# A third pair of PSUM banks for the units of an edge loop, and every chunk's products two units later

## The chip, the cores and the metric

The kernel runs on one core of one Trainium2 chip. The metric is the device time of one execution in microseconds (us), lower is better. Five engines matter: TensorE (PE in the profile, with PEld for its weight loads), VectorE (DVE), ScalarE (ACT), GpSimd (POOL) and SyncE (SP, which issues transfers).

## The reference, cut to what matters

A graph of 12,500 nodes (64 features each) and 400,000 edges, sorted by destination. Two layers share the edges:

```python
# layer 0: a weight per edge and kernel k, from 3 edge attributes
gauss = exp(sum(-0.5 * (attr - mu)**2 / (eps + sigma**2)))          # E x 3
summed = segment_sum(einsum(x[src] @ g, gauss), dst)                 # per destination
x = layernorm(x + silu(summed / cnt + x @ root_w + bias + x))
# layer 1: two mean aggregations over the same edges
h = relu(x @ W_self1 + mean(x[src] -> dst) @ W_neigh1 + b1)
x = layernorm(x + h @ W_self2 + mean(h[src] -> dst) @ W_neigh2 + b2)
```

## The kernel before, in words

The kernel first sorts out indices and tables. Then comes the edge loop, which the change touches; then layer 0's dense part; and last the two mean aggregations of layer 1, done as dense matmuls with a matrix of edge counts that the edge loop has left in DRAM.

The edge loop goes over 98 edge tiles of 4096 edges (32 batches of 128). It does two jobs for each tile.

**Chunks (layer 0).** A tile has 4 chunks of 8 batches. GpSimd gathers the source rows of every batch by an indirect transfer (line 481), so 32 of them for a tile. ScalarE scales each batch by its three edge weights (`rows`, line 525: one call does 2 batches, 6 instructions, so 4 calls make a chunk) into `wgath`, which has room for two chunks. VectorE builds one-hots of the destinations (`prepare`, lines 1184 and 1190) and TensorE multiplies one-hots by `wgath` into the PSUM bank `sums` (`chunk`, line 718, the "products" of a chunk). A chunk whose edges reach into a second tile of destinations is done in two passes (more for a third tile); VectorE adds `sums` to the accumulator after each (`add_sums`, line 1119). One-hots have one buffer, so the next pass's wait for TensorE to have read them.

**Units (count matrix).** A tile has 16 units, four to a chunk. For a unit VectorE builds one-hots (`ones_at`, lines 1134 and 1136: 1 + 2 instructions for each of two windows), up to four units ahead of TensorE; TensorE multiplies them into a pair of PSUM banks (`unit`, line 732, 4 matmuls), and ScalarE copies the pair to SBUF (line 553; it is called the unit's copy below). Tiles 0 to 3 use loops of variable length (`first_tile`), tiles 4 to 15 two pairs of one-hots for each window (so twice the VectorE work a unit), and tiles 16 to 97 one pair (the "light" tiles).

**Leftovers (`listed`).** Edges that the fixed one-hots of tile t do not cover are done in tile t+1, after its second unit (after its first where there are two pairs): VectorE waits for all units of t, builds the one-hots (1124, 1127), TensorE multiplies (681, 689), VectorE adds the result to the counts (1253), takes a maximum (1217) and a new base (1212). The two engines alternate, so neither can run ahead there. SyncE then writes the tile's counts to DRAM (line 371) and loads tables and indices for later tiles.

There is no scheduler: each engine works through its own list in the order written, and semaphores hold it back. TensorE's order in a tile is: products of chunk 0 (issued at the end of the tile before), units 0 to 3 (with `listed` after unit 1), products of chunk 1, units 4 to 7, and so on. VectorE follows the same order. ScalarE's list for the four copies of a chunk's units, with the rows of the chunk after it, is: rows, rows, copy, rows, copy, rows, copy, copy. Units alternate between two pairs of banks, `pw[0]` and `pw[1]`, so a unit waits for the copy of the unit two before it (`a_evac`). The banks of `pw[2]` are `sums` and the bank of `listed`; `pw[3]` is unused in this loop.

Of the kernel before, what the change touches and what calls it, by code (L numbers as in the profile page):

```python
# [13 lines left out]
P = 128  # L14
# [6 lines left out]
NT = 98  # L21
# [31 lines left out]
def gnn_kernel(nc, x, src, dst, attr, g, mu, sigma, root_w, bias, w_self1, w_neigh1, b1,  # L53
# [18 lines left out]
    with ExitStack() as ctx:  # L72
# [122 lines left out]
        pb = [pw[i // 2][:, i % 2, :] for i in range(8)]  # L195
        sums = pb[4]
# [291 lines left out]
        def _(act):  # L488
# [40 lines left out]
            def windows(i, s, last):  # L529
                act.wait_ge(a_st[s], 16 * i + 1)  # L530
                act.sem_inc(s_tick[2], 1)
                for u in range(U):
                    ahead = u < U - 1 or not last
                    s2, u2 = (s, u + 1) if u < U - 1 else (1 - s, 0)
                    i2 = i if (u < U - 1 or s == 0) else i + 1
                    if ahead:

                        act.wait_ge(a_chunk, 2 * U * i + (U * s + u + 1))
                        act.sem_inc(s_tick[2], 1)
                        if u2 == 0:  # L540
                            act.wait_ge(a_col, 64 * i2 + (32 * s2 + 33))
                            act.sem_inc(s_tick[2], 1)
                        act.wait_ge(a_g[s2][u2], 16 * CB * (i2 + 1))
                        act.sem_inc(s_tick[2], 1)
                    if ahead:
                        for v in range(2):
                            rows(s2, u2, v)
                    for jj in range(4):
                        j = 4 * u + jj
                        if ahead and 1 <= jj <= 2:  # L550
                            rows(s2, u2, jj + 1)
                        act.wait_ge(a_used, 2 * NU * i + (s * NU + j + RU + 1))
                        act.copy(stage[:, s, :, j * 2 * W:(j + 1) * 2 * W].rearrange("p h (w n) -> p w h n", w=2),  # L553
                                 pw[j % 2][:, :, 0:CW].rearrange("p w (h n) -> p w h n", n=W)).then_inc(a_evac, 1)
# [61 lines left out]
        def _(pe):  # L616
# [105 lines left out]

            def unit(t, n, pairs_w):

                g = t * NU + (n + 1)
                pe.wait_ge(a_evac, g)
                pe.wait_ge(a_pair, g)
                for w in range(2):
                    for p in range(pairs_w):
                        r = ((2 * n + w) * pairs_w + p) % (2 * RU)  # L730
                        for b in range(2):
                            ins = pe.matmul(pw[n % 2][:, w, 0:CW], lo1h[:, r, :, b], comp[:, r, b, :],  # L732
                                            start=(p == b == 0), stop=(p == pairs_w - 1 and b == 1))
                            if n % (NU // U) == 0 and w == p == b == 0:
                                ins.then_inc(a_chunk, 1)
# [5 lines left out]
            def first_tile(t):  # L741

                s = pe.snap(t % 2, min_val=0, max_val=1)
                for u in range(U):
                    if u:
                        chunk(t, s, u)
                    if u % 2 == 0:
                        pe.load(many_w, tab[0:1, bass.ds(s * TW_ + (T_X + u // 2 * LW), LW)])
                    for n in range(u * NU // U, (u + 1) * NU // U):
                        pe.wait_ge(a_evac, t * NU + (n + 1))  # L750
                        pe.sem_inc(s_tick[0], 1)
                        for w in range(2):
                            pairs(pw[n % 2][:, w, :], part_of(many_w[(2 * n + w) % LW], 1, PK, NB // 2), lambda q: q % (2 * RU),
                                  a_chunk if n % (NU // U) == 0 and w == 0 else None)
                        pe.matmul(pw[n % 2][:, 1, 0:1], zero[:, 0:P], zero[:, 0:1], start=False, stop=False,
                                  skip_group_check=True).then_inc(a_used, 1)
                pe.sem_inc(a_list, 1)
                chunk(t + 1, next_of(t), 0)
# [9 lines left out]
            def tile_counts(t, pairs_w, late=True, last=False):  # L768
                for u in range(U):
                    if u:  # L770
                        chunk(t, None, u)
                    for n in range(u * NU // U, (u + 1) * NU // U):
                        unit(t, n, pairs_w)
                        if late and n == 2 // pairs_w - 1:

                            listed(next_of(t) if not isinstance(t, int) else 1 - t % 2)
                pe.reg_mov(xw, words[T_X - T_TILES])
                pe.reg_mov(xn, words[T_XT - T_TILES])
                if not last:
                    chunk(t + 1, next_of(t) if not isinstance(t, int) else 1 - t % 2, 0)  # L780

            chunk(0, 0, 0)
# [7 lines left out]
            tile_counts(NT - 1, 1, last=True)  # L790
# [96 lines left out]
        def _(dve):  # L887
# [332 lines left out]
            def first_tile(t):  # L1220

                s = slot_of(t)
                base_of(t)
                for u in range(U):
# [7 lines left out]
                    if u < U - 1:  # L1232
                        prepare(t, s, u + 1)
                    else:
                        prepare(t + 1, slot_of(t + 1), 0)
# [22 lines left out]
            def tile_counts(t, pairs_w, late=True, last=False):  # L1258
                s = slot_of(t)
                at_hand(t, pairs_w)  # L1260
                if not late:
                    base_of(t)
                for u in range(U):
# [15 lines left out]
                    if u < U - 1:  # L1279
                        prepare(t, s, u + 1)  # L1280
# [3 lines left out]
                if not last:  # L1284
                    prepare(t + 1, slot_of(t + 1), 0)

            prepare(0, 0, 0)
# [12 lines left out]
            tile_counts(NT - 1, 1, last=True)  # L1300
# [214 lines left out]
```

## Time and profile before

| | |
|---|---|
| time, median of 3 runs | 7516.43 us (7511.72 to 7524.36) |
| the profiled execution: its time, its span | 7518.19 us, 7516.0 us |
| span to about 450 us | indices, tables |
| about 450 to 5450 us | edge loop; its light tiles from 1712 us on |
| 5450 to 5830 us | layer 0 dense, normalisation |
| 5830 us to the end | layer 1 |
| busy: PE, DVE, ACT, POOL | 72%, 60%, 49%, 43% |

Busy shares are averages over stages that have different limits. In a timeline row the columns are the start in us, the duration in us, the engine, line and operation with operands, how many instructions are merged in the row, and in brackets the idle time before it with what ended it. Ends of matmuls are modelled; two rows can overlap.

### The profile page before, as it was taken

To read this page: it belongs to the slowest core of one execution; us is meant where nothing else is said; L and a number is where in the kernel's file an instruction comes from. 1 tells how busy PE (TensorE), PEld (TensorE's weight loads), DVE (VectorE), ACT (ScalarE), POOL (GpSimd) and SP (SyncE) were. 2 spreads that over 40 slices of the span, in tenths; PEclk is the share of its full clock that TensorE was granted. 3 is DMA by queue.
4 is the path that set the end of the run, shared out by engine and by line. 5 is a ranking of instruction groups with operands and counts; after the bars stand their busy time and mean duration, and the time that the engine had idled before them with its cause. 6 is when DMAs were issued, how large, how long until landed. Compare 5 with 4: busy or idle time off the path is not lost.

```text
span 7516.0 us, 156702 instructions
## 1 busy us (share of the span) xinstructions
PE 5409.6 (72%) x36926; PEld 4190.6 (56%) x36927; DVE 4529.0 (60%) x16594; ACT 3646.0 (49%) x11389; POOL 3251.4 (43%) x3146
## 2 busy tenths in 40 slices
PE   1566666665677676767676676766644899999999
PEld 1223434333455454544545455554433899999999
DVE  4676888877777777777777776777733222222222
ACT  3223555556777777777777776777601000000000
POOL 4022455555677777777677766666300000000000
PEclk5556799987888888888888988888855999999999
DMA  2001122222233333322222222222210999999998
GB/s 73 30 25 43 50 71 70 70 69 89 92 94 94 100 103 94 94 93 93 92 92 93 93 92 91 92 91 80 77 35 10 358 382 381 380 368 385 385 387 342
DMA packets 267886, 1080.99 MB, mean 144 GB/s; under 512 B 152902, under 2 KB 153926, under 8 KB 204102
## 3 DMA queue, kind: packets, MB, share of 16 engines
q1 hardware_dynamic: 152502, 968.66, 33.3%
q0 software_dynamic: 100352, 102.96, 7.0%
q10 hardware_dynamic: 14902, 8.11, 0.5%
q14 instruction: 107, 0.88, 0.0%
q8 instruction: 23, 0.38, 0.0%
HBM read 751.67 MB, written 327.81 MB: 144 GB/s over the span
## 4 chain that ended last, share of the span: by engine, by line
PE 47%; DVE 16%; ACT 15%; issue 13%; DVEq 7%; DMA 2%; ACTq 0%; SPq 0%
PE pw L858 21%; PE pw L718 14%; ACT rE L525 10%; PE pw L732 6%; DVE rE L1136 5%; ACT rB L553 3%; PE pw L689 3%; DVE rE L1134 2%; DVE rE L1127 2%; PE pw L829 1%; DVEq L1124 1%; DVE rE L1190 1%; DVEq L1269 1%; DVEq L1136 1%; DVE rB L1253 1%
## 5 line engine op out<-in xcount | busy, mean ns | idle before, releaser
L481 POOL DMA_INDIRECT rE<-in_x,idx x3136 | 3249.2, 1036 | 2110.2 <-issue 967.8
L525 ACT ACTIVATE rE<-rE,cols 128x64 f32<-128x64 f32 x9408 | 2376.7, 342 | 9.4 <-DMA tab<-tab_d 9.4
L732 PE MATMUL pw<-rE 128*128 128x396 f16 x6784 | 1461.4, 354 | 947.6 <-DVE rE L1136 562.2
L553 ACT CAST rB<-pw 128x792 bf16<-128x792 f32 x1568 | 1247.9, 812 | 1778.1 <-PE pw L732 1318.7
L718 PE MATMUL pw<-rE 128*128 128x193 f32 x7824 | 1757.7, 388 | 485.9 <-ACT rE L525 277.5
L718 PEld LDWEIGHTS pw<-rE 128*128 128x128 f32 x7824 | 1615.0, 232 | 677.0 <-issue 371.3
L1136 DVE TENSOR_SCALAR rE<-iperm,gr 128x392 f16<-128x392 f16 x6784 | 1856.9, 314 | 0.0
L732 PEld LDWEIGHTS pw<-rE 128*128 128x128 f16 x6784 | 619.7, 101 | 1681.5 <-ACT rB L553 746.9
L1134 DVE TENSOR_TENSOR rE<-iota,lr 128x256 f16<-128x256 f16 x3392 | 955.4, 282 | 85.6 <-DVE wbase L1212 52.2
L858 PE MATMUL pw<-rB,rA 128*128 128x192 bf16 x9604 | 810.4, 246 | 7.6 <-DMA rA<-count 7.6
L858 PE MATMUL pw<-rE,rA 128*128 128x192 bf16 x9604 | 810.3, 246 | 0.1
L858 PEld LDWEIGHTS pw<-rB,rA 128*128 128x128 bf16 x9604 | 790.4, 98 | 9.1 <-DMA rA<-count 7.7
L858 PEld LDWEIGHTS pw<-rE,rA 128*128 128x128 bf16 x9604 | 790.2, 98 | 1.7
L591 ACT COPY gcol<-pw 128x128 f32<-128x128 f32 x196 | 52.2, 266 | 1522.2 <-PE pw L866 1521.2
L1190 DVE TENSOR_TENSOR rE<-iota,local 128x512 f32<-128x512 f32 x978 | 671.9, 687 | 16.8
L689 PE MATMUL pw<-rE 128*128 x1122 | 403.4, 460 | 246.5 <-DVE rE L1127 237.7
L1184 DVE TENSOR_SCALAR local<-cols,tile 128x8 f32 (+1 forms) x489 | 130.5, 267 | 708.6 <-PE pw L718 479.8
L1127 DVE TENSOR_SCALAR rE<-iperm,gcol,wbase 128x392 f16 x1058 | 366.3, 388 | 6.3
L689 PEld LDWEIGHTS pw<-rE 128*128 x1122 | 108.9, 102 | 461.6 <-issue 427.4
L1451 DVE TENSOR_TENSOR gcol<-pw,bias_t 128x64 f32<-128x64 f32 x98 | 22.0, 225 | 564.7 <-PE pw L871 564.6
L1465 DVE TENSOR_TENSOR gcol<-pw,bias_t 128x64 f32<-128x64 f32 x98 | 22.0, 225 | 500.7 <-PE pw L871 500.7
L1124 DVE TENSOR_TENSOR rE<-iota,locol 128x256 f16 x561 | 192.0, 342 | 196.6 <-issue 111.6
(229 smaller groups left out, 1930.1 us busy)
## 6 DMA issues: line engine op xcount, KB each, us to landing
rA<-count SPq DMA_DIRECT2D x392, 1568.0 KB, 8.4
count<-rB SPq DMA_DIRECT2D x98, 3136.0 KB
rE<-in_x,idx POOLq DMA_INDIRECT x3136, 2.5
cols<-cols_d SPq DMA_DIRECT2D x98, 64.0 KB
cols_d<-rA SPq DMA_DIRECT2D x3, 1568.0 KB, 7.1
rA<-in_edge_attr ACTq DMA_DIRECT2D x1, 4608.0 KB
out<-gcol ACTq DMA_DIRECT2D x97, 32.0 KB, 6.2
rE<-in_x SPq DMA_DIRECT2D x24, 128.0 KB, 2.2
```

The source lines that it names most:

```text
L481: pool.indirect_dma_start(out=gath[:, s, u * CB + b, :], out_offset=None, in_=x, in_offset=bass.IndirectOffsetOnAxis(ap=idx[:, s, u * CB + ...
L525: ins = act.activation(wgath[:, u % 2, b, k * D:(k + 1) * D], gath[:, s, bb, :], ACT.Copy, scale=cols[:, s, 1 + k, bb:bb + 1])
L553: act.copy(stage[:, s, :, j * 2 * W:(j + 1) * 2 * W].rearrange("p h (w n) -> p w h n", w=2), pw[j % 2][:, :, 0:CW].rearrange("p w (h n) -> ...
L689: ins = pe.matmul(bank[:, 0:CW], lo1h[:, bass.ds(r, 1), :, b].rearrange("p o c -> p (o c)"), comp[:, bass.ds(r, 1), b, :].rearrange("p o c ...
L718: ins = pe.matmul(sums[:, 0:AW], onehot[:, bb, :], wgath[:, u % 2, bb, :], start=(bb == 0), stop=(bb == CB - 1))
L732: ins = pe.matmul(pw[n % 2][:, w, 0:CW], lo1h[:, r, :, b], comp[:, r, b, :], start=(p == b == 0), stop=(p == pairs_w - 1 and b == 1))
L858: ins = pe.matmul(pb[s][:, 0:TW], ring[:, s, hi, :], table[:, hi].rearrange("p c d -> p (c d)"), start=False, stop=False, skip_group_check ...
L1124: V.tensor_tensor(lo1h[:, r] if one else lo1h[:, bass.ds(r, 1)].rearrange("p o c b -> p (o c) b"), iota_2[:], locol[:, bass.ds(b, 2)][:, N ...
L1127: ins = V.tensor_scalar(comp[:, r, h, 0:GW] if one else comp[:, bass.ds(r, 1), h, 0:GW].rearrange("p o c -> p (o c)"), iperm[:], gcol[:, b ...
L1134: V.tensor_tensor(lo1h[:, r], iota_2[:], lr[:, None, bass.ds(at, 2)].broadcast_to([P, P, 2]), ALU.is_equal)
L1136: ins = V.tensor_scalar(comp[:, r, h, 0:GW], iperm[:], float(GW * j), gr[:, bass.ds(at + h, 1)], ALU.add, ALU.is_equal)
L1190: V.tensor_tensor(onehot[:, lo:hi, :], iota[:, None, :].broadcast_to([P, CB // 2, P]), local[:, lo:hi, None].broadcast_to([P, CB // 2, P]) ...
```

## The change

Three edits come together. First, units rotate over three pairs of banks, `pu = [pw[0], pw[1], pw[3]]`, so a unit waits for the copy of the unit three before it; since 16 is not a multiple of 3, unit 15 of one tile and unit 0 of the next share `pw[0]`, and unit 0 waits for the copy of unit 15. Second, a chunk's one-hots and products come after the second of its own four units, not before the first: chunk 0 of a tile thus comes after `listed`. Third, ScalarE does a quarter of the next chunk's rows behind each copy. `prepare` loses its load of table words, which is now `words_of` at the start of a tile, and the signal `a_chunk` moves to the third unit of a chunk.

```diff
+        pu = [pw[0], pw[1], pw[3]]
...
-                    if ahead:
-                        for v in range(2):
-                            rows(s2, u2, v)
                     for jj in range(4):
                         j = 4 * u + jj
-                        if ahead and 1 <= jj <= 2:
-                            rows(s2, u2, jj + 1)
                         act.wait_ge(a_used, 2 * NU * i + (s * NU + j + RU + 1))
                         act.copy(stage[:, s, :, j * 2 * W:(j + 1) * 2 * W].rearrange("p h (w n) -> p w h n", w=2),
-                                 pw[j % 2][:, :, 0:CW].rearrange("p w (h n) -> p w h n", n=W)).then_inc(a_evac, 1)
+                                 pu[j % 3][:, :, 0:CW].rearrange("p w (h n) -> p w h n", n=W)).then_inc(a_evac, 1)
+                        if ahead:
+                            rows(s2, u2, jj)
...
+            def evacuated(t, n):
+
+                if n == 0:
+                    pe.wait_ge(a_evac, t * NU + 2)
+                elif n >= 3:
+                    pe.wait_ge(a_evac, t * NU + n)
+
             def unit(t, n, pairs_w):
 
-                g = t * NU + (n + 1)
-                pe.wait_ge(a_evac, g)
-                pe.wait_ge(a_pair, g)
+                evacuated(t, n)
+                pe.wait_ge(a_pair, t * NU + (n + 1))
...
-            def tile_counts(t, pairs_w, late=True, last=False):
+            def tile_counts(t, pairs_w, late=True):
+                s = pe.snap(t % 2, min_val=0, max_val=1) if not isinstance(t, int) else t % 2
                 for u in range(U):
-                    if u:
-                        chunk(t, None, u)
                     for n in range(u * NU // U, (u + 1) * NU // U):
                         unit(t, n, pairs_w)
                         if late and n == 2 // pairs_w - 1:
 
                             listed(next_of(t) if not isinstance(t, int) else 1 - t % 2)
+                        if n % (NU // U) == 1:
+                            chunk(t, s, u)
...
-            chunk(0, 0, 0)
...
+            def words_of(t, s):
+                dve.wait_ge(a_col, t * 32 + 33)
+                dve.sem_inc(s_tick[3], 1)
+                dve.load(words, tab[0:1, bass.ds(s * TW_, T_X + 2)])
+
             def prepare(t, s, u):
 
-                if u == 0:
-                    dve.wait_ge(a_col, t * 32 + 33)
-                    dve.sem_inc(s_tick[3], 1)
-                    dve.load(words, tab[0:1, bass.ds(s * TW_, T_X + 2)])
...
                             base_of(t)
-                    if u < U - 1:
-                        prepare(t, s, u + 1)
+                        if n % (NU // U) == 1:
+                            prepare(t, s, u)
```

`first_tile` is changed in the same way on TensorE and VectorE, and the products of chunk 0 of tile 0, which stood ahead of the loop, go into it.

## Rows read from the trace of the kernel before

**Rows 1.** Busy time by stretch: two-pair and earlier tiles, light tiles, layer 1.

```profile
600.00:1650.00 1050.00, 669.99 (x3096) 398.38 (x3096) 842.81 (x3290) 550.91 (x1715) 498.28 (x480) 0.83 0.20 64
1712.00:5450.00 3738.00, 2589.75 (x12001) 1840.55 (x12001) 2709.33 (x10173) 2781.29 (x8910) 2570.91 (x2496) 0.87 0.29 92
5830.00:7516.00 1686.00, 1657.89 (x19992) 1653.45 (x19992) 425.94 (x1765) 81.00 (x294) 0.00 (x0) 0.99 0.97 375
```

**Rows 2.** Groups of instructions in the light tiles, 1712 to 5450 us.

```profile
L481 POOL DMA_INDIRECT rE<-in_x,idx x2496 | 2570.9, 1030 | 1092.7 <-issue 732.8 <-DMA idx<-idx_d 266.0 <-ACT rE L525 93.9
L525 ACT ACTIVATE rE<-rE,cols 128x64 f32<-128x64 f32 x7632 | 1928.9, 343 | 0.0
L718 PE MATMUL pw<-rE 128*128 128x193 f32 x6608 | 1481.3, 387 | 390.9 <-ACT rE L525 250.9 <-DVE rA L1119 117.7 <-DVE rE L1190 22.1
L553 ACT CAST rB<-pw 128x792 bf16<-128x792 f32 x1278 | 1011.4, 811 | 968.4 <-PE pw L732 967.9
```

**Rows 3.** Waits in the light tiles: total, times, longest.

```profile
PE pw L732 <- ACT rB L553: 364.9, 477, 1.3
PE pw L732 <- DVE rE L1136: 335.2, 131, 4.3
```

**Rows 4.** Timeline of ScalarE in a light tile.

```profile
4071.72 1.52 ACT L553 CAST rB<-pw 128x792 bf16<-128x792 f32 x2
4073.13 2.98 ACT L525 ACTIVATE rE<-rE,cols 128x64 f32<-128x64 f32 x12
4076.06 0.82 ACT L553 CAST rB<-pw 128x792 bf16<-128x792 f32 x1
...
4081.77 2.98 ACT L525 ACTIVATE rE<-rE,cols 128x64 f32<-128x64 f32 x12
4090.09 0.82 ACT L553 CAST rB<-pw 128x792 bf16<-128x792 f32 x1 [5.33 <-PE pw L732]
```

**Rows 5.** Timeline of TensorE in the same stretch.

```profile
4072.46 2.89 PE L718 MATMUL pw<-rE 128*128 128x193 f32 x16 [1.18 <-ACT rE L525]
4075.19 1.51 PE L732 MATMUL pw<-rE 128*128 128x396 f16 x8
4076.93 0.85 PE L732 MATMUL pw<-rE 128*128 128x396 f16 x4 [0.24 <-ACT rB L553]
4079.07 0.85 PE L732 MATMUL pw<-rE 128*128 128x396 f16 x4 [1.29 <-ACT rB L553]
4081.07 4.56 PE L718 MATMUL pw<-rE 128*128 128x193 f32 x16 [1.15 <-ACT rE L525]
4086.49 2.89 PE L718 MATMUL pw<-rE 128*128 128x193 f32 x16 [0.85 <-DVE rA L1119]
...
4095.11 4.56 PE L718 MATMUL pw<-rE 128*128 128x193 f32 x16 [1.16 <-DVE rE L1190]
```

**Rows 6.** Timeline of TensorE over a light tile's first units, chunk 0 in one pass.

```profile
4188.96 2.89 PE L718 MATMUL pw<-rE 128*128 128x193 f32 x16 [1.16 <-DVE rE L1190]
...
4194.02 0.51 PE L689 MATMUL pw<-rE 128*128 x2 [0.73 <-DVE rE L1127]
4198.43 2.81 PE L732 MATMUL pw<-rE 128*128 128x396 f16 x8 [3.90 <-DVE rE L1136]
4201.24 2.89 PE L718 MATMUL pw<-rE 128*128 128x193 f32 x16
```

**Rows 7.** Timeline of VectorE in the same place.

```profile
4196.84 0.29 DVE L1134 TENSOR_TENSOR rE<-iota,lr 128x256 f16<-128x256 f16 x1 [0.57 <-DVE wbase L1212]
...
4199.53 0.42 DVE L1184 TENSOR_SCALAR local<-cols,tile 128x8 f32 x1
4199.99 0.69 DVE L1190 TENSOR_TENSOR rE<-iota,local 128x512 f32<-128x512 f32 x1
```

**Rows 8.** Timeline of TensorE, another tile, chunk 0 in two passes.

```profile
4139.97 4.46 PE L718 MATMUL pw<-rE 128*128 128x193 f32 x16 [1.40 <-ACT rE L525]
...
4158.39 1.97 PE L718 MATMUL pw<-rE 128*128 128x193 f32 x5
```

**Rows 9.** Timeline of VectorE at the end of a tile of two pairs.

```profile
1503.31 0.23 DVE L1184 TENSOR_SCALAR local<-cols,tile 128x8 f32 x1 [4.00 <-issue]
...
1507.29 0.18 DVE L1205 COPY lr<-locol 128x80 bf16 x1 [2.15 <-issue]
```

More of the change, by code:

```diff
@@ L731, in unit @@
                         for b in range(2):
-                            ins = pe.matmul(pw[n % 2][:, w, 0:CW], lo1h[:, r, :, b], comp[:, r, b, :],
+                            ins = pe.matmul(pu[n % 3][:, w, 0:CW], lo1h[:, r, :, b], comp[:, r, b, :],
                                             start=(p == b == 0), stop=(p == pairs_w - 1 and b == 1))
-                            if n % (NU // U) == 0 and w == p == b == 0:
+                            if n % (NU // U) == 2 and w == p == b == 0:
                                 ins.then_inc(a_chunk, 1)
@@ L743, in first_tile @@
                 s = pe.snap(t % 2, min_val=0, max_val=1)
+                pe.wait_ge(a_col, 32 * t + 33)
+                pe.sem_inc(s_tick[0], 1)
                 for u in range(U):
-                    if u:
-                        chunk(t, s, u)
                     if u % 2 == 0:
@@ L749, in first_tile @@
                     for n in range(u * NU // U, (u + 1) * NU // U):
-                        pe.wait_ge(a_evac, t * NU + (n + 1))
+                        evacuated(t, n)
                         pe.sem_inc(s_tick[0], 1)
                         for w in range(2):
-                            pairs(pw[n % 2][:, w, :], part_of(many_w[(2 * n + w) % LW], 1, PK, NB // 2), lambda q: q % (2 * RU),
-                                  a_chunk if n % (NU // U) == 0 and w == 0 else None)
-                        pe.matmul(pw[n % 2][:, 1, 0:1], zero[:, 0:P], zero[:, 0:1], start=False, stop=False,
+                            pairs(pu[n % 3][:, w, :], part_of(many_w[(2 * n + w) % LW], 1, PK, NB // 2), lambda q: q % (2 * RU),
+                                  a_chunk if n % (NU // U) == 2 and w == 0 else None)
+                        pe.matmul(pu[n % 3][:, 1, 0:1], zero[:, 0:P], zero[:, 0:1], start=False, stop=False,
                                   skip_group_check=True).then_inc(a_used, 1)
+                        if n % (NU // U) == 1:
+                            chunk(t, s, u)
                 pe.sem_inc(a_list, 1)
-                chunk(t + 1, next_of(t), 0)
             def listed(s):
@@ L776, in tile_counts @@
                             listed(next_of(t) if not isinstance(t, int) else 1 - t % 2)
+                        if n % (NU // U) == 1:
+                            chunk(t, s, u)
                 pe.reg_mov(xw, words[T_X - T_TILES])
                 pe.reg_mov(xn, words[T_XT - T_TILES])
-                if not last:
-                    chunk(t + 1, next_of(t) if not isinstance(t, int) else 1 - t % 2, 0)
-            chunk(0, 0, 0)
             with pe.Fori(0, DT, 1) as i:
@@ L789, in _ @@
                 tile_counts(i + T4, 1)
-            tile_counts(NT - 1, 1, last=True)
+            tile_counts(NT - 1, 1)
             listed((NT - 1) % 2)
@@ L1231, in first_tile @@
                                      wbase[:, 2 * n + w:2 * n + w + 1], 0, lambda q: q % (2 * RU))
[L1232 to L1235 removed]
+                        if n % (NU // U) == 1:
+                            prepare(t, s, u)
                 dve.wait_ge(a_evac, t * NU + (NU + 2))
@@ L1256, in listed, with tile_counts @@
                 bound_of(t, s)
-            def tile_counts(t, pairs_w, late=True, last=False):
+            def tile_counts(t, pairs_w, late=True):
                 s = slot_of(t)
+                words_of(t, s)
                 at_hand(t, pairs_w)
@@ L1278, in tile_counts @@
                             base_of(t)
-                    if u < U - 1:
-                        prepare(t, s, u + 1)
+                        if n % (NU // U) == 1:
+                            prepare(t, s, u)
                 for k in range(2):
@@ L1283, in tile_counts @@
                 dve.reg_mov(xn, words[T_XT])
-                if not last:
-                    prepare(t + 1, slot_of(t + 1), 0)
-            prepare(0, 0, 0)
             with dve.Fori(0, DT, 1) as i:
@@ L1299, in _ @@
                 tile_counts(i + T4, 1)
-            tile_counts(NT - 1, 1, last=True)
+            tile_counts(NT - 1, 1)
             listed(NT - 1, (NT - 1) % 2)
```

2 lines of the change are left out of this document (1 added, 1 removed).

## The prediction, made before the changed kernel ran

> **What bounds the kernel now.** I read the busy time by stretch first. Layer 1 runs TensorE at 98% and the change does not touch it [rows 1]. The light tiles, 82 of them in 3738 us, 45.6 us each, fill no engine: PE 69%, DVE 72%, ACT 74% [rows 1]. So a chain of waits sets their pace. The tiles before them are VectorE's (843 of 1050 us busy) [rows 1].
>
> The timelines show the light chain. Call S the start of a chunk's products. ScalarE's cycle is four copies and four calls of rows. The two copies at 4071.72 start 4.34 us before the copy at 4076.06, and 1.41 of that are the copies, so a call of rows costs about 1.45 and a copy 0.70; four of each are 8.6 us [rows 4]. That is also the distance between the products at 4072.46 and 4081.07, 8.61 [rows 5]. In such a stretch ScalarE never idles.
>
> The chain through TensorE is as long. From S: 2.73 until the chunk's first unit starts, 0.75 for the unit (half of the 1.51 for two), 0.13 until its copy starts [rows 5], then copy, rows, copy, rows (4.3), then about 0.65 from the last row to the next S: 2.73 + 0.75 + 0.13 + 4.3 + 0.65 = 8.56. The two chains tie. When TensorE is late, ScalarE cannot go on: it stands at a copy with rows behind it. That happens in two cases. A second pass puts 3.7 to 5.4 us into the products, and the copy at 4090.09 waited 5.33 [rows 4, 5]. And products take 2.89 us or 4.56 [rows 5]: the same 16 matmuls, near 2.4 and near 1.2 GHz; the mean clock of the stretch was granted at 0.87 [rows 1]. All 6608 product matmuls are 413 passes and took 1481.3 us; at 2.89 each they would take 1194, so the low clock costs 288 us, 3.5 us a tile [rows 2].
>
> At a tile's head `listed` stops both engines. From its matmul (over at 4194.5) TensorE waits 3.90 us for VectorE; from S of chunk 0 to S of chunk 1 are 12.28 us, at high clock for the products [rows 6].
>
> **The change part by part.** *Third pair of banks.* Units waited for copies 477 times, 364.9 us in all [rows 3]. But the units that wait are the third and the fourth behind the products; the chain above goes through the first of them and ScalarE's list. The wait at 4079.07 ends 1.2 us before the next products, which waited for rows and not for it [rows 5]. Removed: nothing from the chain. VectorE may get a little further ahead, and is not on this chain. Gain 0; its other bound is all 364.9 us, a rival below.
>
> *Rows one behind each copy, products two units later.* In the new list the last two calls of rows for chunk u+1 stand behind the copies of units 4u+2 and 4u+3, and these units now come right behind the products of chunk u. The chain is products, unit, copy, rows, copy, rows, products: the same terms, 8.56. ScalarE's cover while the products run is copy, rows, copy, rows, 4.3 us; before it was copy, copy, rows, rows, also 4.3. So a late pass starves ScalarE as it does now. In the middle of a tile I take 0.
>
> *The tile's head.* Before, from S of chunk 3 to S of chunk 2 of the next tile: 8.61, 12.28, 8.61, together 29.5 (high clock) [rows 5, 6]. After, from S of chunk 3: unit 14 is done at 3.48, its copy and rows end at 5.75, the copy of unit 15 ends at 6.6. Unit 0 of the next tile shares its bank and waits for that; units 0 and 1 end at 8.15, the matmul of `listed` at 8.6 (VectorE's one-hots for it need unit 15 alone and are ready by about 6). Then VectorE: from the end of that matmul at 4194.53 to its next one-hot at 4196.84 are 2.3 us; then the local indices (0.3), the first half of the chunk's one-hots (0.6) and about 0.6 until the products, as at 4199.99 to 4201.24 (1.25) [rows 6, 7]. That gives S of chunk 0 at 12.4. Units 2 and 3 follow; S of chunk 1 at 12.4 + 8.56 = 20.95, of chunk 2 at 29.55. So before and after differ by 0.1 us: what the products gain by running beside VectorE's next one-hots goes back in the wait of unit 0 (2.1 us: without it `listed` would end with VectorE's one-hots), and in a whole round of ScalarE behind chunk 0. Term: +0.1 a tile.
>
> *Second passes.* 413 passes for 82 tiles are 1.04 second passes a tile [rows 2]. For chunk 0 one costs 18.42 − 12.28 = 6.1 us now (S at 4139.97 to 4158.39, against the head above), of which some 0.7 is slow products in the first [rows 6, 8], since the one-hots of units 0 and 1 stand behind it; after, they stand ahead of it and it costs some 3.7 to 5.4. For chunk 3 the table words and one-hots of units 0 and 1 will stand behind it and cost up to 0.7 more. With a quarter of the passes each, −0.4 + 0.2 = −0.2 a tile (bounds −0.4 to +0.2).
>
> *TensorE's clock.* Today idle time between two products comes in small pieces, 0.24, 1.29 and 1.15 us with a unit between [rows 5]. With three pairs the four units run in one burst: 2.73 + 4 × 0.75 = 5.75, then idle to 8.61 in one piece of 2.9 us. After today's pieces the products are sometimes fast (4072.46) and sometimes slow (4081.07) [rows 5]; after the 3.90 at the head two units took 2.81 where they take 1.51 [rows 5, 6]. 2.9 us lies between. Slow products cost 4.56 − 2.89 = 1.67, say 1.6, and they lie on the chain. Now they cost 3.5 a tile, about two of four chunks. After, chunk 0 is always slow (it stands behind the 3.9 of `listed`), and I take 7 in 10 for the other three: (1 + 2.1) × 1.6 = 4.95, so +1.45 a tile. Bounds: two of four slow, 3.2, −0.3; all four at 1.67, 6.7, +3.2.
>
> The Trainium skill ("TensorE: Matmul & The Clock Gate", A second HAM failure mode: psum-queue depth-cycling) describes a kernel that cycled through PSUM banks and whose engine idled briefly between groups so often that its clock went up and down, at a cost in throughput. The trace agrees with its products of 2.89 and 4.56.
>
> *Tiles 4 to 15.* VectorE sets the pace. At a tile's end it stands 4.00 us and 2.15 us with nothing to wait for, before `prepare` of chunk 0 and before the next tile's first copies [rows 9]; the words' load and the start of the tile are now one place. I take −1 us a tile, −12 (bounds 0 and −26). The wait for the copy of unit 15 hides behind VectorE's one-hots of two pairs for unit 0. *Start.* Units 0 and 1 of tile 0 no longer wait for chunk 0's products: −2. GpSimd: 32 gathers of 1030 + 294 ns are 42.4 us a tile [rows 2], under 45.6, so hidden; it becomes the floor if a tile gets under 42.4.
>
> **Sum.** Light tiles: 0.1 − 0.2 + 1.45 = 1.35 a tile, × 82 = +111. With −12 and −2: +97 us on the profiled execution's 7518.2, so 7615. The median shown is 1.8 us lower: **7613 us**. By the bounds: (0.1 − 0.4 − 0.3) × 82 − 26 − 2 = −77 and (0.1 + 0.2 + 3.2) × 82 = +287, so 7440 to 7803 for this case at its widest.
>
> **The rivals.** *A, forecast: the bursts cost clock.* Chance 0.56.
>
> *B, the clock stays as it is.* The burst's idle piece might count no more than today's three; then the clock term is 0 and the sum −0.1 × 82 − 14 = −22: 7494. For it: the sum of idle is equal. Against: the one long piece there is now, 3.90 us, is followed by slow units [rows 6]. With the bound −0.3 it is −47, with a clock term of +0.4 it is +11. Chance 0.22.
>
> *C, faster: the third pair feeds ScalarE through a second pass.* Place: a chunk in two passes. If TensorE had three uncopied units in hand when it starts them, ScalarE would have one copy and one call of rows more to do, 2.15 us of the 5.33 that it stood [rows 4]. Price: 2.15 × 1.04 × 82 = −183, 7333. It decides if TensorE gets more than two units ahead of ScalarE before the products; by the lists it has exactly two, since the products wait for rows that stand behind earlier copies. Chance 0.12.
>
> *D, the bank waits were the bound.* Then all of the 364.9 us could go [rows 3], but gathers hold a tile at 42.4 us: (45.6 − 42.4) × 82 = 262, so 7254. Against: the products' own waits are for rows [rows 5]. Chance 0.06. The Trainium skill ("Perfetto Trace Analysis", Optimizing Tensor Performance, Matmuls) says that independent groups should rotate through different banks so that the copy of one overlaps the next one's matmuls. The trace shows that overlap already with two pairs.
>
> *E, the head costs more.* Unit 0's wait plus a late load of words on VectorE, 4 us instead of 1 as at 1503 [rows 9], in half of the tiles on the chain: 1.5 × 82 = +123 on top of A, 7736. Chance 0.04.
>
> **How the numbers follow.** A change under 0.2% (15 us) is about what a measurement of this kernel cannot tell from none. A gives slower, but 0.05 of its 0.56 lie within 0.2% and 0.01 beyond, on the faster side; B is divided between faster (0.14) and the same (0.08); C and D are faster; E is slower. Faster 0.33, same 0.13, slower 0.54. The range leaves out D, half of C and the upper tail of A and E: 7340 to 7760. The likeliest case's own range is 7530 to 7740.
>
> **What would show it.** In the changed profile: waits of line 732 for copies nearly gone in the middle of tiles, yet products 8.6 us apart at high clock and about 10.2 at low, with one TensorE gap near 2.9 us ahead of them; a mean product matmul over 387 ns; a gap of about 1.5 us before unit 0, ended by a copy; about 3.8 us between `listed` and the products of chunk 0; ScalarE still waiting some 5 us at a second pass. Wrong if products come less than 8.5 us apart, if the mean product matmul is 387 ns or less, or if GpSimd's idle per gather goes to its 0.3 us of issue alone.

## The result, and the profile after

The changed kernel takes **7995.2 us** (median of 8 runs, 7991.5 to 7998.3) against 7514.1 before: ratio **1.064** (95% interval 1.063 to 1.065). The prediction said 7613 with a range up to 7760. The direction was right. The loss is five times the one forecast.

The page gives a span of 7991.9 us at a mean granted clock of 0.82 (0.85 before). Busy times by stretch, the same three stretches as [rows 1] (columns: window, its length, busy us of PE, PEld, DVE, ACT and POOL with instructions, granted clock, DMA share, GB/s):

```profile
600.00:1690.00 1090.00, 665.70 (x3080) 401.57 (x3079) 840.52 (x3276) 550.21 (x1716) 498.94 (x484) 0.81 0.19 61
1712.00:5928.00 4216.00, 2789.67 (x12119) 2140.78 (x12117) 2736.25 (x10267) 2800.11 (x9006) 2562.39 (x2521) 0.82 0.26 82
6300.00:7991.00 1691.00, 1657.69 (x19992) 1653.29 (x19992) 433.17 (x1767) 80.84 (x294) 0.00 (x0) 0.99 0.96 374
```

DVE, ACT and POOL did the work of before. VectorE takes one maximum for each tile (line 1217 before), called the tile's bound below. From tile 16's bound to tile 97's, 81 tiles, the light tiles took 4236.7 us, 434 more than before (3803.1), or 5.35 a tile. Tile 16's bound came 44 us later. Layer 1 is unchanged. The groups that answer to [rows 2], 1800 to 5900 us (columns as there):

```profile
L483 POOL DMA_INDIRECT rE<-in_x,idx x2476 | 2518.4, 1017 | 1498.6 <-issue 712.5 <-DMA idx<-idx_d 416.9 <-ACT rE L527 369.2
L527 ACT ACTIVATE rE<-rE,cols 128x64 f32<-128x64 f32 x7543 | 1942.8, 343 | 0.0
L717 PE MATMUL pw<-rE 128*128 128x193 f32 x6533 | 1727.4, 438 | 1054.9 <-ACT rE L527 644.5 <-DVE rA L1123 361.7 <-DMA tab<-tab_d 48.7
L550 ACT CAST rB<-pw 128x792 bf16<-128x792 f32 x1258 | 1014.1, 806 | 1365.3 <-PE pw L737 1364.4
```

A product matmul takes 438 ns for 387. The waits of TensorE in the same stretch (columns as in [rows 3]):

```profile
PE pw L717 <- ACT rE L527: 644.5, 235, 3.1
PE pw L717 <- DVE rA L1123: 361.7, 162, 4.3
PE pw L737 <- DVE rE L1140: 165.8, 134, 5.9
PE pw L737 <- ACT rB L550: 113.1, 47, 2.5
```

The waits of units for copies fell from 364.9 us to 113.1 as expected, and the 47 that are left stand at a tile's head. The products' waits for ScalarE's rows rose from 250.9 to 644.5. The timeline of TensorE over a head and the next chunk shows both (this answers to [rows 5, 6]):

```profile
3222.04 4.56 PE L717 MATMUL pw<-rE 128*128 128x193 f32 x16 [3.03 <-ACT rE L527]
3226.43 1.51 PE L737 MATMUL pw<-rE 128*128 128x396 f16 x8
3230.40 1.52 PE L737 MATMUL pw<-rE 128*128 128x396 f16 x8 [2.45 <-ACT rB L550]
3231.76 0.16 PE L680 MATMUL pw<-zero 128*128 128x1 bf16 x1
3231.78 0.50 PE L688 MATMUL pw<-rE 128*128 x2
3236.38 4.56 PE L717 MATMUL pw<-rE 128*128 128x193 f32 x16 [4.10 <-DVE rA L1123]
3240.78 2.86 PE L737 MATMUL pw<-rE 128*128 128x396 f16 x16
3246.66 4.56 PE L717 MATMUL pw<-rE 128*128 128x193 f32 x16 [3.03 <-ACT rE L527]
```

Read it from 3222.04, chunk 3. Products at low clock, units 14 and 15, 2.45 us of idle time for the copy of unit 15, units 0 and 1 and `listed`, 4.10 us for VectorE, chunk 0, four units in a burst, 3.03 us for rows, chunk 1. The burst is there as forecast. The distance from chunk 0 to chunk 1 is 10.28 us, which the prediction gave to slow products. But here every chunk is slow. ("Slow" is a pass at low clock, 4 us and more for 2.89.) The first pass of chunks 0, 1, 2 and 3 takes over 4 us in 80 of the 80 light tiles read. Before it was 69, 11, 11 and 66 of 79. The units behind the products are not slow: 4819 of the 5176 unit matmuls of the light tiles take 327 to 375 ns and most of the others some 540. So the clock is back at its high level in the burst at 3240.78, and low again behind the idle piece that follows.

ScalarE in the same place (answers to [rows 4]):

```profile
3233.75 0.80 ACT L550 CAST rB<-pw 128x792 bf16<-128x792 f32 x1
3234.45 1.55 ACT L527 ACTIVATE rE<-rE,cols 128x64 f32<-128x64 f32 x6
3241.65 0.82 ACT L550 CAST rB<-pw 128x792 bf16<-128x792 f32 x1 [5.65 <-PE pw L737]
3242.36 1.54 ACT L527 ACTIVATE rE<-rE,cols 128x64 f32<-128x64 f32 x6
```

ScalarE waits 5.65 us at the third copy of its list for the chunk, that of unit 2. That unit stands behind the products, and two calls of rows that chunk 1 needs stand behind the copy. Products, unit, copy, rows, copy, rows, products is one loop, and each step waits for the one before it.

### The profile page after: what moved, and what is told of

Its sections match the earlier page's. It is cut to its first block, busy times and chain, and to the rows that moved or that the text cites. A ratio compares the mean times of both kernels' runs of the same rounds, so it can differ in the third digit from the quotient of the medians.

```text
span 7991.9 us, 155222 instructions
## 1 busy us (share of the span) xinstructions
PE 5571.6 (70%) x36926; PEld 4477.8 (56%) x36927; DVE 4530.3 (57%) x16594; ACT 3634.7 (45%) x11389; POOL 3216.2 (40%) x3146
## 4 chain that ended last, share of the span: by engine, by line
PE 52%; ACT 14%; issue 13%; DVE 12%; DVEq 6%; DMA 2%; ACTq 0%; SPq 0%
PE pw L717 23%; PE pw L862 20%; ACT rE L527 9%; PE pw L737 5%; DVE rE L1140 4%; ACT rB L550 3%; PE pw L688 2%; DVE rE L1138 2%; DVE rE L1131 1%; DVEq L1173 1%; PE pw L833 1%; DVEq L1128 1%; DVE rA L1123 1%; DVE rB L1257 1%; DMA rE<-in_x 1%
## 5 line engine op out<-in xcount | busy, mean ns | idle before, releaser
L483 POOL DMA_INDIRECT rE<-in_x,idx x3136 | 3214.1, 1025 | 2598.8 <-issue 954.8
L717 PE MATMUL pw<-rE 128*128 128x193 f32 x7824 | 2033.3, 433 | 1127.5 <-ACT rE L527 675.9
L717 PEld LDWEIGHTS pw<-rE 128*128 128x128 f32 x7824 | 1865.1, 262 | 1321.6 <-issue 897.8
L527 ACT ACTIVATE rE<-rE,cols 128x64 f32<-128x64 f32 x9408 | 2421.7, 342 | 8.4 <-DMA tab<-tab_d 8.4
L550 ACT CAST rB<-pw 128x792 bf16<-128x792 f32 x1568 | 1266.7, 808 | 2268.8 <-PE pw L737 1796.9
L737 PE MATMUL pw<-rE 128*128 128x396 f16 x6784 | 1357.7, 347 | 571.3 <-DVE rE L1140 440.4
L737 PEld LDWEIGHTS pw<-rE 128*128 128x128 f16 x6784 | 655.3, 102 | 1186.1 <-DVE rE L1140 576.6
```

The lines of the kernel that those rows point to most:

```text
L483: pool.indirect_dma_start(out=gath[:, s, u * CB + b, :], out_offset=None, in_=x, in_offset=bass.IndirectOffsetOnAxis(ap=idx[:, s, u * CB + ...
L527: ins = act.activation(wgath[:, u % 2, b, k * D:(k + 1) * D], gath[:, s, bb, :], ACT.Copy, scale=cols[:, s, 1 + k, bb:bb + 1])
L717: ins = pe.matmul(sums[:, 0:AW], onehot[:, bb, :], wgath[:, u % 2, bb, :], start=(bb == 0), stop=(bb == CB - 1))
L737: ins = pe.matmul(pu[n % 3][:, w, 0:CW], lo1h[:, r, :, b], comp[:, r, b, :], start=(p == b == 0), stop=(p == pairs_w - 1 and b == 1))
```

## The experiments

All ratios are against the kernel before, run beside it on the same chip. The filler is a run of matmuls of zeros, 128x256, into a pair of banks that is free; it does no work of the kernel and changes no output:

```
def warm(bank, k):
    for _ in range(k):
        pe.matmul(bank[:, 0:2 * P], zero[:, 0:P], zero[:], start=True, stop=True, ...)
```

**1. How much is the clock?** In the changed kernel, in light tiles, 12 fillers ahead of every chunk's products, into the next unit's pair once that is copied:

```
 if n % (NU // U) == 1:
+    if pairs_w == 1:
+        evacuated(t, n + 1)
+        warm(pu[(n + 1) % 3][:, 0, :], 12)
     chunk(t, s, u)
```

> The changed kernel with filler on TensorE in the light tiles: 12 matmuls of 256 columns of zeros ahead of each chunk's products, into the bank of the next unit, where TensorE now idles 3.0 us (4.1 us at a tile's head). They add work and take no wait away. Theory 1 (the burst of four units leaves one long gap, the clock is granted at its low level for every first pass, 4.56 in place of 2.89 us, and that is on the chain): products fall to 2.89 us, the distance between them from 10.28 to about 8.6 us, some 6.5 us a light tile, x 82 = 530 us, so about 7460. Rival (the products are late for another reason and their length is only a symptom that nothing waits for): 7995 or some us more.

7542.3 us, ratio 1.003 (1.002 to 1.005). The product matmul came down to 345 ns, and only chunk 0 had slow first passes (34 of 80). The low clock costs this kernel 453 us or more; what it cost the kernel before is the next question.

**2. The same for the kernel before.** Fillers into the pair that it leaves free: 8 behind a chunk's third unit, 12 behind `listed`, 6 ahead of the products.

> The kernel before with filler on TensorE in the light tiles, into the unused pair of banks: 8 matmuls of 256 columns of zeros behind the third unit of a chunk, 6 ahead of a chunk's products, 12 behind the leftovers. Theory 1: all products take 2.89 us, 3.5 us a light tile less, x 82 = -288 us, but gathers hold a tile at 42.4 us, so about 7250. Rival (filler only delays the products): 7514 or slower.

**7287.8 us, ratio 0.970 (0.968 to 0.972)**, with all first passes fast but for 6 of 79 of chunk 0: the old kernel lost at least 226 us to the clock. It may be more, because GpSimd is close behind: it takes 1037 ns and 305 ns of issue for a gather, 42.9 us for the 32 of a tile, and the filled tiles took 44.1 (from tile 16's bound to tile 97's).

**3. New order with two pairs, and third pair alone.** The second is the kernel before with `pu[n % 3]` and the waits of `evacuated`, nothing else.

```
-        pu = [pw[0], pw[1], pw[3]]
+        pu = [pw[0], pw[1]]
...
-                evacuated(t, n)
+                pe.wait_ge(a_evac, t * NU + (n + 1))
```

> The changed kernel with only two pairs of banks, so that a unit waits for the copy of the unit two before it; chunks, rows and the rest as in the changed kernel. Theory 1: the idle time of TensorE is broken up again, the clock is as often low as in the kernel before, 3.4 us a light tile come back, x 82 = 280 us: about 7715. Rival (the new order of chunks and rows costs the time, the banks do not matter): 7995, or slower, since a wait is added.

> The kernel before with the third pair of banks alone; chunks and rows in the old order. Theory 1: the four units behind a chunk's products run in one burst, one gap near 2.9 us follows, every first pass is at the low clock: 3.4 us a light tile more, x 82 = +280 us, about 7795. Rival (order of chunks and rows): 7514, or a little faster since 365 us of waits for copies go.

Two pairs in the new order: 7891.4 us, ratio 1.050 (1.048 to 1.052). Third pair alone: 7603.4, ratio 1.011 (1.009 to 1.013). Both expectations gave the burst too much. It costs some 90 to 100 us in either order. With two pairs nearly all products were slow too (313 of 320 first passes), although the idle time ahead of them stood in the small pieces of [rows 5] (columns as there):

```profile
3235.96 4.45 PE L717 MATMUL pw<-rE 128*128 128x193 f32 x16 [4.10 <-DVE rA L1120]
3240.25 1.51 PE L734 MATMUL pw<-rE 128*128 128x396 f16 x8
3241.99 0.85 PE L734 MATMUL pw<-rE 128*128 128x396 f16 x4 [0.24 <-ACT rB L550]
3244.13 0.85 PE L734 MATMUL pw<-rE 128*128 128x396 f16 x4 [1.29 <-ACT rB L550]
3246.13 4.49 PE L717 MATMUL pw<-rE 128*128 128x193 f32 x16 [1.15 <-ACT rE L527]
```

So something in the order, not in the banks, costs 377 us.

**4. Is it chunk 0's place?** Chunk 0 now stands right behind the idle time after `listed`; before, units 2 and 3 stood there. Filler ahead of chunk 0 alone, ahead of chunks 1 to 3 alone, and ahead of chunk 0 alone with two pairs:

```
-    if pairs_w == 1:
+    if pairs_w == 1 and u == 0:     # the second kernel: u > 0
```

> The changed kernel with the filler of the first experiment ahead of chunk 0's products alone. Theory 1 (place: chunk 0 at low clock behind the idle time after `listed` starts the low clock, and each slow pass hands it on to the next chunk 10.28 us later): with chunk 0 fast, products 2 and 3 are mostly fast too, about three quarters of the 453 us that the filler ahead of all chunks gave come back, 7995 - 340 = 7655. Theory 2 (burst: each chunk's own idle piece of 2.9 us drops its clock): only chunk 0's own pass gains, 1.67 x 82 = 137, 7858.

> The changed kernel with the filler ahead of chunks 1, 2 and 3 alone. Both theories: these three are fast, chunk 0 slow, 7542 + 1.67 x 82 = 7680. Rival: the slow pass of chunk 0 also makes the copy and rows of the next chunk late and the filler cannot hide it, 7750 or more.

> The new order with two pairs (7891.4 us, nearly all products at low clock) and filler ahead of chunk 0 alone. Here the idle time ahead of a chunk is in small pieces as before the change. Theory 1 (place): chunk 0 slow behind the idle time after `listed` is what keeps chunks 1 to 3 slow, so with it fast chunks 1 and 2 are fast as in the kernel before: 7891 - 137 - 200 = 7555. Theory 2 (own idle time): only chunk 0 gains, 7891 - 137 = 7754.

Chunk 0 alone: 7872.9 us, ratio 1.048 (1.046 to 1.050). Chunks 1 to 3 alone: 7655.3, ratio 1.018 (1.017 to 1.020). The gains are 122 and 340 us, in sum 462, against 453 of both together. Chunk 0 was fast in 44 of 80 tiles, and in 39 of these 44 chunk 1 was slow all the same. My theory of the place falls for the changed kernel: with three pairs each chunk pays for the idle piece ahead of it, whatever the pass before was. With two pairs, 7720.3 us, ratio 1.028 (1.026 to 1.031), a gain of 171, between the expectations: slow first passes of chunks 0 to 3 went from nearly all to 29, 43, 60 and 64 of 80. Here a slow pass is handed on: chunk 1 was slow in 29 of 29 tiles behind a slow chunk 0, and in 14 of 51 behind a fast one. With small pieces the place does count, in part.

**5. Filler in the head too, and the third pair at equal clock.** The changed kernel with 12 more fillers behind unit 15; the kernel before with the third pair and as many fillers as in experiment 2, which now go into the next unit's pair once that is copied.

> The changed kernel with filler ahead of every chunk and, behind unit 15, in the idle 2.46 us before unit 0. Theory: units 0 and 1 and the matmul of `listed` now take 1.52 instead of 2.82 us, chunk 0 starts at 12.7 instead of 14.3 us behind chunk 3: 1.3 to 1.6 us a tile, 7542 - 120 = 7420. Rival: VectorE's side of the head is as late and nothing is gained, 7542.

> The kernel before with the third pair of banks and with filler in all its idle pieces. It shows what the third pair is worth at equal clock, against 7287.8 with two pairs. Theory: no unit's wait was on the chain, so nothing, 7280 to 7300. Rival: units run ahead of the copies and take some of the 364.9 us of waits for copies off, 7200 or less.

The first: 7494.5 us, ratio 0.997 (0.996 to 0.998), 48 us less than without the head's filler for the 120 that I expected. The second: 7297.4, ratio 0.971 (0.969 to 0.973), the same as with two pairs (0.968 to 0.972). At high clock the third pair gained nothing that can be seen: the chunks in the middle of a tile are 8.6 us apart with and without it. GpSimd is so near in both that a gain of more than some 90 us could not have shown; experiment 8 has the third pair where GpSimd is further off. The 89 us that it cost alone are clock: the first passes of a tile's four chunks sum to 16.4 us with it and 15.2 without, some 100 us in 80 tiles.

**6. What keeps the filled changed kernel 207 us above the filled kernel before?** Two candidates. VectorE loads its table words at a tile's start, and stands there. The first row is VectorE at such a place, the second TensorE at another tile's head, whose unit 0 waits for VectorE (experiment 5's first kernel; last column the idle time before):

```profile
2081.97 0.42 DVE L1221 COPY lr<-locol 128x40 bf16 x1 [4.27 <-issue]
```

```profile
2598.51 2.83 PE L737 MATMUL pw<-rE 128*128 128x396 f16 x8 [4.58 <-DVE rE L1151]
```

One kernel loads the words of the next tile ahead of chunk 3's one-hots (the few still needed are kept in registers of their own). The other deals the banks so that unit 0 takes unit 14's pair.

```
 if n % (NU // U) == 1:
+    if u == U - 1:
+        ...                               # words[9], [10], [T_CHUNK + 3] into kept
+        words_of(t + 1, slot_of(t + 1))
     prepare(t, s, u, now)
```

```
+bank = [n % 3 for n in range(NU - 2)] + [0, 2]
...
-    pu[n % 3][:, w, 0:CW]
+    pu[bank[n]][:, w, 0:CW]
```

> The changed kernel with filler in all idle pieces (7494.5 us), and with VectorE's load of the next tile's words moved ahead of chunk 3's one-hots, where VectorE waits for products anyway. Theory 1: the 1.2 to 4.7 us that VectorE stands at the start of a tile are that load; in some 8 of 25 tiles unit 0 waits for it, by 0.5 to 3.5 us, so 60 us come back: 7435. Theory 2: they are the jump back to the start of the tile's loop, wherever the load stands: 7495.

> The changed kernel with filler in all idle pieces (7494.5 us), and the banks dealt so that unit 0 of a tile takes the pair of unit 14 and not of unit 15. Theory: unit 0 starts 0.9 us earlier in the two thirds of the tiles where VectorE is not late, 50 us, 7445. Rival: `listed` waits for something else then and nothing is gained, 7495.

Words early: **7386.5 us**, ratio 0.983 (0.981 to 0.984), 108 us less. The stall went with the load; it is now ahead of the one-hots' local indices, and `lr` waits no more in the light tiles (the second row is the stall):

```profile
DVE local L1200 <- PE pw L717: 334.2, 113, 6.5
DVE local L1200 <- issue: 168.1, 60, 4.1
```

It is not free there. On the mean the head (start of chunk 3 to start of chunk 1) went from 26.6 to 25.1 us, but chunk 2 to chunk 3 from 9.56 to 10.07, most of it behind a chunk 2 in two passes. So the 108 us are some 124 from the head and 27 from the tiles ahead of the light ones, less some 41.

The other map: 7578.0 us, ratio 1.008 (1.007 to 1.010), 84 us slower. From chunk 3 to chunk 0 took 12.23 us for 12.71 (medians), but from chunk 2 to chunk 3 10.99 for 8.64: the filler ahead of chunk 3 goes into unit 12's pair and waits for its copy. That miss is of the filler's making and says little about the map.

**7. ScalarE's row order undone, all else as changed.**

```
+if ahead:
+    for v in range(2):
+        rows(s2, u2, v)
 for jj in range(4):
     j = 4 * u + jj
+    if ahead and 1 <= jj <= 2:
+        rows(s2, u2, jj + 1)
     ...
-        if ahead:
-            rows(s2, u2, jj)
```

> The changed kernel with ScalarE's rows in the order of before (two calls, copy, call, copy, call, copy, copy), all else as changed. By the prediction's chain the products then follow the unit that releases the rows by 2.9 + 4.3 + 0.65 us, two calls more than now: 10.6 us from chunk to chunk at high clock and 12.3 at low, so some 2 us x 3 x 82 = 490 more, 8485. If rows are not on the chain: 7995.

**7400.6 us, ratio 0.985 (0.983 to 0.987).** I expected 8485. Undoing this part takes 594 us off, and what is left of the change makes the kernel faster. TensorE and ScalarE in the middle of a tile of it:

```profile
3220.79 2.89 PE L719 MATMUL pw<-rE 128*128 128x193 f32 x16 [0.87 <-DVE rA L1125]
3223.52 2.49 PE L739 MATMUL pw<-rE 128*128 128x396 f16 x12
3226.49 0.85 PE L739 MATMUL pw<-rE 128*128 128x396 f16 x4 [0.48 <-DVE rE L1142]
3228.06 2.89 PE L719 MATMUL pw<-rE 128*128 128x193 f32 x16 [0.72 <-DVE rA L1125]
3230.78 2.49 PE L739 MATMUL pw<-rE 128*128 128x396 f16 x12
```

```profile
3225.82 2.98 ACT L527 ACTIVATE rE<-rE,cols 128x64 f32<-128x64 f32 x12
3228.69 0.80 ACT L554 CAST rB<-pw 128x792 bf16<-128x792 f32 x1
3229.39 1.55 ACT L527 ACTIVATE rE<-rE,cols 128x64 f32<-128x64 f32 x6
3230.83 0.81 ACT L554 CAST rB<-pw 128x792 bf16<-128x792 f32 x1
```

Chunks start 7.27 us apart. From 1800 to 5250 us the products wait for VectorE's sums and, 22 times, for table words by the trace's naming; never for rows. My expectation read `a_chunk` wrongly: the signal has one in hand from the start, so rows for chunk u+1 wait for the chunk before u, not for u. And the last call of rows for a chunk stands behind the copy of a unit that TensorE ran ahead of the previous chunk's products. So the loop through the products is cut. In the middle of the tile shown ScalarE does not stop; its idle time comes at the head in one piece, 8.33 us at this tile's and 10.30 at the next. The clock follows: chunks 1, 2 and 3 are slow in 0, 0 and 13 of 80 tiles, without any filler. The first passes sum to 14.0 us a tile for 18.5, which is some 360 of the 594 us.

**8. The four corners.** The place of the products alone (old row order, new place, two pairs), and the row order alone in the kernel before:

> Old row order, products at their new place, and two pairs of banks: the place of the products alone. Theory: with rows off the chain TensorE runs up to the copies, and with two pairs it waits for one copy more at each unit: 1.5 us a chunk, 7400 + 4 x 1.5 x 82 / 2 = 7650. Rival: the third pair is worth nothing here either, 7400.

> The kernel before with ScalarE's rows one behind each copy, nothing else. Revised theory: the last call of rows for a chunk now stands behind the copy of the unit directly ahead of the products, so from S of a chunk: 2.73 products, 0.75 first unit, 0.13, four copies and four calls of rows 8.6, 0.65 until the next S: 12.9 us instead of 8.6 to 9.4, at high clock, and 14.5 at low. 3.5 to 5 us for three or four chunks of 82 tiles: 900 to 1600 more, 8500 to 9100. If the row order cost only what it cost at the new place (472 us with two pairs): 7990.

| row order | products | pairs | us | ratio |
|---|---|---|---|---|
| ahead | old place | 2 | 7514 | 1 |
| ahead | new place | 2 | 7419.4 | 0.988 (0.986 to 0.990) |
| ahead | new place | 3 | 7400.6 | 0.985 (0.983 to 0.987) |
| behind each copy | old place | 2 | 9352.9 | 1.244 (1.242 to 1.246) |
| behind each copy | new place | 2 | 7891.4 | 1.050 (1.048 to 1.052) |
| behind each copy | new place | 3 | 7995.2 | 1.064 (1.063 to 1.065) |

The place of the products gains some 90 us, the row order loses 472 with two pairs and 594 with three. With the old row order and the new place the third pair is worth 19 us, within the intervals; the 7650 that I expected without it did not come. At the old place it loses 1839, since the last rows stand behind the copy of the unit directly ahead of the products. Two starts of chunks there are 14.69 us apart, at the low clock that the revised theory put at 14.5:

```profile
4024.38 4.64 PE L715 MATMUL pw<-rE 128*128 128x193 f32 x16 [5.44 <-ACT rE L525]
...
4039.07 5.51 PE L715 MATMUL pw<-rE 128*128 128x193 f32 x16 [5.49 <-ACT rE L525]
```

The total came out above its 8500 to 9100, at 9353.

**9. The best of it.** Old row order, new place, three pairs, with filler in the head's two idle pieces (18 and 20 fillers); with the words early; with both:

> The kernel with the old row order and the rest of the change (7400.6 us) and filler in the two long idle pieces of a tile's head, before unit 0 and before chunk 0. Theory: with rows ahead only the head is left at low clock (units 0 and 1 2.82 instead of 1.51 us, products of chunk 0 5.0 instead of 2.89), 3.3 us a tile, cut by what then waits for ScalarE's copies and by the 42.4 us that GpSimd's gathers take a tile where it now is 45.0: at most 81 x 2.6 = 210, say half, 7295. Rival: the head waits for ScalarE's copies and nothing is gained, 7400.

> The kernel with the old row order (7400.6 us) and VectorE's words loaded ahead of chunk 3's one-hots. Theory: as with the filler (where it gave 108 us) the late load delays unit 0 in a third of the tiles: 7300. Rival: here unit 0 waits for ScalarE's copies and not for VectorE, 7400.

> Both of the former on the kernel with the old row order. Theory: the gains add until the gathers of GpSimd set the pace (42.4 us a tile, 7190 in all): 7220. Rival: one wait hides behind the other, 7290.

Filler: 7275.4 us, 0.969 (0.967 to 0.971). Words: 7348.5, 0.978 (0.976 to 0.981). Both: **7259.6, 0.966 (0.964 to 0.968)**, faster than both kernels, by 249 us than the one before on the same chip and by 736 than the changed one. The gains do not add, most likely because GpSimd is the bound by then. In the kernel with filler it waits for little but its own issue:

```profile
L483 POOL DMA_INDIRECT rE<-in_x,idx x2464 | 2574.8, 1045 | 776.3 <-issue 737.5 <-ACT rE L527 31.4 <-DMA idx<-idx_d 7.3
```

1045 + 305 ns (737.5 us over its 2420 such waits), times 32, are 43.2 us a tile; the tiles took 43.5.

This kernel with filler also says what the row order costs when the clock is high: 7494.5 us with the rows behind each copy, 7275.4 with the old order, 219 us. And the new place of the products, worth some 90 us as the clock goes, shows only 12 with filler, third pair included (7275.4 for 7287.8), where GpSimd is near in both.

## Why the prediction was wrong, by its own steps

**The sum** had two terms that matter: the clock, +119 us, and everything else, −22. The runs measure both. Filled, the changed kernel loses 501 us of its time and the kernel before 226, so the clock's part of the change is 274, or 3.3 a tile, as far as both fillings do the same. The filled kernels differ by 207, so everything else is +207 and not −22. The split is not exact: GpSimd cuts short what the kernel before can gain, and the filler left chunk 0 slow in 38 of 80 tiles of the changed kernel. The two errors work against each other, and the durations of the first passes, below, give some 270 as well.

**TensorE's clock** is one of the two steps that failed, in its count and not in its price. A slow first pass costs about what I took. But I took 7 in 10 of chunks 1 to 3, and it was 10 in 10; chunk 0, behind 4.10 us of idle time, takes 5.0 us on the mean and not 4.56. First passes sum to 18.5 us a tile for 15.2, +3.3, beyond the +1.45 and at the bound of +3.2 that I kept for "all four". I priced it as chances of single chunks. But the idle piece of 3.03 us (2.07 behind two passes) stands ahead of every chunk, and it is enough by itself: in experiment 4, behind idle pieces of 2.0 us and more, chunk 1 was slow behind 39 of 44 fast chunks 0, and chunk 2 behind 5 of 5 fast chunks 1.

**The head.** The place of each instruction was right: with the clock high, chunk 3 to chunk 0 takes 12.71 us (median) for my 12.4. What failed here, the second step, is the term of +0.1 a tile, which held no load of words. That was rival E, to which I gave 0.04: the load of the words on VectorE, now directly ahead of unit 0's one-hots. I priced it at 123 us; taking it off the head gave some 124 there, and 108 in all. Its stall was in [rows 9]; before the change it stood ahead of chunk 0's one-hots, which had slack there: the products waited for these one-hots 22.1 us in all [rows 2]. Some 27 of the 108 us fall ahead of tile 16's bound. Chunk 3 in two passes was part of it: 5.8 us more than one pass (18.52 for 12.71, medians, filled), where chunk 0 before costs 4.4 (16.80 for 12.37). I had said 0.7 more and took off 0.4 for chunk 0.

**Tiles 4 to 15.** I took −12; tile 16's bound came 44 us later. The two stalls of [rows 9] did become one, but of their joint length (up to 6.31 us), and it is now waited for. With the words early the bound comes 27 us earlier than with filler alone.

**Third pair: nothing from the chain, gain 0.** Right, as far as GpSimd lets it show: at equal clock 7297.4 us for 7287.8 (experiment 5). The Trainium skill's rule that independent groups should rotate through different banks ("Perfetto Trace Analysis", Optimizing Tensor Performance, Matmuls) bought nothing that the intervals can tell: 0.985 (0.983 to 0.987) for 0.988 (0.986 to 0.990) where the chain was cut. Its account of a kernel whose clock goes up and down as it cycles through banks ("TensorE: Matmul & The Clock Gate", A second HAM failure mode: psum-queue depth-cycling) fits the 89 us that the third pair costs alone.

**Rows and products: "the same terms, 8.56. In the middle of a tile I take 0".** At high clock right: 8.61 to 8.65 in the filled kernel (medians). But it hid what mattered. Moving the products cuts the loop between TensorE and ScalarE; moving the rows closes it again. I summed the two parts as one, saw that the terms were equal, and did not ask what each is worth alone: −90 and +472 us with two pairs. Rival C wanted ScalarE kept busy by the third pair. It is the moved products with the rows ahead that do it, with two pairs as well.

**The number of tiles.** I divided the 3738 us of [rows 1] by 82. But [rows 2] has 1278 copies, 16 to a tile, so the stretch holds 80 tiles of 46.8 us, and the first of the 82 light tiles begin before it. The sum hardly feels it (80 times 1.35 for 82 times), but GpSimd's 42.4 us had more room under a tile than I wrote, so rival D's price of 262 us was too small.

The shares of the clock and the words are shown by runs, the split of the clock as far as said above. Of the 207 us at equal clock, 108 are the words. Of the other 99 the traces show the place and not the cause: tile 16's bound still comes 19 us later than in the filled kernel before, and in the light tiles the way from chunk 2 to chunk 3 is 0.55 us longer, nearly all of it with the early load, and the head 0.4. Chunk 0, of which 21 of 80 first passes are still slow, has its part in the head; how much was not measured. Unit 0's wait for unit 15's pair was not settled, since its experiment brought a wait of its own. And the 207 us hang on the row order: with the rows ahead and filler the same late load is in the kernel, and it takes 7275.4 us, no more than the filled kernel before.

## What to carry to other kernels

When a change moves two engines' work together and the chain keeps the same terms, price each move alone: one may cut a loop that the other closes. A loop is cut when what an engine waits for was released by work ahead of the last round, as the rows here were. And when an engine's clock depends on its idle time, and the schedule puts the same idle piece ahead of every round, low clock is not a chance of each round: take all rounds slow, and test it with cheap filler, which shows most of the clock's share in one run, up to the next engine's bound. Then look at who is next: here GpSimd at 43.2 us a tile.

## What the hardware did that I had not expected

- Filler, 68 matmuls of zeros a tile at 135 ns each (675.1 us for 5004), took 226 us off a kernel whose TensorE was busy 69% of the light tiles. The granted clock rose from 0.87 to 0.98 (1800 to 5000 us).
- The clock went down and up again in every chunk. All 320 first passes read in the light tiles of the changed kernel took over 4 us, behind idle pieces of 2.0 to 4.5 us, while second passes, 0.87 us behind a first, took 2.89, and most unit matmuls behind them some 330 ns, their time at high clock.
- VectorE stands 1.2 to 4.7 us at the load of 21 words into registers (80 times in the light tiles of experiment 5's first kernel), and the stall follows the load to its new place (experiment 6).
